# Scores of two key tiles in four PSUM banks, projections in two banks of 512 columns, and weights filled up to 128 x 128

**Profile.** One profiled execution on the slowest core, in us unless ns is written; L12 is line 12 of the kernel. 1 busy time (PEld: TensorE's weight loads), 2 busy tenths in 40 slices (PEclk: granted clock), 3 DMA queues, 4 the chain that ended last, 5 costly groups with the idle time before them and its releaser, 6 DMA issues.

```text
span 2092.7 us, 51830 instructions; the slowest of 8 cores (2061.1 to 2092.7 us)
## 1 busy us (share of the span) xinstructions
PE 1889.4 (90%) x18404; PEld 1169.0 (56%) x18404; DVE 1071.4 (51%) x2027; ACT 966.8 (46%) x1693; POOL 887.6 (42%) x1011
## 2 busy tenths in 40 slices
PE   1699989778679989999999999999999999999997
PEld 0365656555446655665656665555566566565443
DVE  3454554666666656455454533665533333333365
ACT  1244445434342115655655555443455555555750
POOL 1112212655633885665666444444344444444000
PEclk9687989988889999999999999999999999999685
DMA  9866694876943564443543213343321221100133
GB/s 176 160 99 100 119 143 67 163 141 145 153 118 57 104 123 95 83 91 82 93 88 75 42 29 57 95 112 100 106 37 29 34 37 29 34 11 24 41 123 140
DMA packets 280988, 186.01 MB, mean 89 GB/s; under 512 B 227042, under 2 KB 255844, under 8 KB 280740
## 3 DMA queue, kind: packets, MB, share of 16 engines
q1 hardware_dynamic: 204436, 137.86, 27.4%
q0 software_dynamic: 76304, 44.83, 16.6%
HBM read 151.98 MB, written 41.94 MB: 93 GB/s over the span
## 4 chain that ended last, share of the span: by engine, by line
PE 73%; DVE 10%; issue 5%; DMA 5%; POOL 4%; ACT 2%; SPq 1%; DVEq 0%; POOLq 0%; ACTq 0%
PE PJ L752 36%; PE U L799 8%; PE PJ L629 7%; PE S L788 6%; PE PJ L638 4%; PE PJ L815 3%; PE RB L788 3%; DVE Mf L918 2%; PE PJ L825 2%; DMA xs<-x 2%; DVE st L849 1%; DMA xn<-hi 1%; DVE sd L884 1%; PE PJ L763 1%; POOL lo L526 1%
## 5 line engine op out<-in xcount | busy, mean ns | idle before, releaser
L752 PE MATMUL PJ<-wF,xn 128*128 128x320 bf16 x6144 | 926.8, 300 | 10.4 <-DVE x1s L1122 6.3
L1054 DVE TENSOR_TENSOR prod<-PJ,gatesf 128x320 bf16<-128x320 f32 x768 | 373.6, 491 | 630.4 <-PE PJ L752 625.3
L752 PEld LDWEIGHTS PJ<-wF,xn 128*128 128x128 bf16 x6144 | 567.1, 98 | 223.9 <-issue 25.3
L1286 ACT ACTIVATE P<-S,bias 128x512 bf16<-128x512 f32 x683 | 448.0, 685 | 358.2 <-PE S L788 181.0
L542 POOL TENSOR_TENSOR acc<-prod 128x256 f32<-128x256 bf16 x192 | 142.4, 742 | 508.9 <-DVE prod L1054 507.2
L629 PE MATMUL PJ<-xn,wB 128*128 128x512 bf16 x1024 | 274.4, 423 | 81.2 <-DMA xn<-hi 62.9
L1286 ACT ACTIVATE P<-RB,bias 128x512 bf16<-128x512 f32 x341 | 233.4, 685 | 193.3 <-PE S L788 175.7
L788 PE MATMUL S<-qT,kT 64*128 64x512 bf16 x683 | 210.8, 397 | 17.5 <-POOL va L556 10.1
L799 PEld LDWEIGHTS U<-va,P 128*128 128x128 bf16 x4096 | 158.4, 99 | 121.3 <-issue 120.2
L799 PE MATMUL U<-va,P 128*128 128x65 bf16 x4096 | 219.6, 197 | 2.0 <-DVE oall L1093 2.0
L629 PEld LDWEIGHTS PJ<-xn,wB 128*128 128x128 bf16 x1024 | 101.3, 106 | 212.5 <-issue 146.4
(11 more groups left out here) (98 smaller groups left out, 2004.0 us busy)
## 6 DMA issues: line engine op xcount, KB each, us to landing
xs<-x SPq DMA_DIRECT2D x64, 512.0 KB, 4.7
wF<-Wkv POOLq DMA_DIRECT2D x16, 1280.0 KB, 9.9
x1d<-xs SPq DMA_DIRECT2D x32, 512.0 KB, 4.3
x1s<-x1d SPq DMA_DIRECT2D x32, 512.0 KB, 3.5
y<-x1s SPq DMA_DIRECT2D x32, 512.0 KB, 2.6
wB<-Wqkv POOLq DMA_DIRECT2D x48, 256.0 KB, 9.0
wF<-Wq POOLq DMA_DIRECT2D x8, 1280.0 KB, 10.6
rd<-rst SPq DMA_DIRECT2D x64, 128.0 KB, 2.3
```

The costliest lines, as they stand in the source:

```text
L752: mm = te.matmul(ps[:, 0:320], xn[b][:, a * T + t * 128:a * T + (t + 1) * 128], wF[kind][:, a * 640 + hh * 320:a * 640 + (hh + 1) * 320], ...
L1054: v.tensor_tensor(out=prod[gc % 3][:, k % 2 * 640:(k % 2 + 1) * 640].rearrange("p (e j) -> p e j", e=EF)[:, :, hh * 64:hh * 64 + 64], in0= ...
L1286: sc.activation(out=P[e % 4][hh][:, :], in_=SR[(2 * k + hh) % 3][:, :], func=AF.Exp, bias=bias[:, 2 * (p % 2) + hh:2 * (p % 2) + hh + 1], ...
```

**Starting point.**

| what | value |
|---|---|
| time, median of 3 runs | 2079.3 us (2076.29 to 2080.46) |
| profiled execution, its time | 2094.2 us |
| its slowest core's span | 2092.7 us (cores 2061.1 to 2092.7) |
| TensorE busy | 1889.4 us, 90% |
| VectorE, ScalarE, GpSimd busy | 1071.4, 966.8, 887.6 us |
| TensorE's share of the chain that ended last | 73% |
| projection matmuls (L752) | 6144, 926.8 us busy |
| score matmuls (L788) | 1024, 210.8 + 135.7 us busy |
| matmuls with v (L799) | 4096, 219.6 us busy |
| output stage (L815, L825) | 192 and 768 matmuls |

**Task.**

```python
# x: (16, 2048, 1024); two residual layers
x = x + retention(layernorm(x))      # 16 heads of 64, decay mask, group norm over heads
h = layernorm(x)                     # below: 8 heads H, 5 experts E, DH = 64
ss, sd = sigmoid(h @ Ws), sigmoid(h @ Wd)            # (b, t, H, E)
ms, md = topk_mask(ss, 3), topk_mask(sd, 3)
q5 = (h @ Wq).reshape(b, t, H, E, DH)
k5, v5 = split((h @ Wkv).reshape(b, t, 2, H, E, DH))
q = einsum('bthed,bthe->bhtd', q5, sd * md)          # gated sum over the experts
k = einsum('bthed,bthe->bhtd', k5, ss * ms)
v = einsum('bthed,bthe->bhtd', v5, ss * ms)
attn = softmax(einsum('bhid,bhjd->bhij', q * DH ** -0.5, k))
o = einsum('bhij,bhjd->bihd', attn, v)
x = x + einsum('bthem,bthe->btm', (o @ Wo).reshape(b, t, H, E, 1024), md)
```

**Patch.**

- A projection chunk is a full bank of 512 columns, and five chunks make four token tiles. A tile's 640 columns are cut at the bank's end, so an accumulation has 512, 384, 256 or 128 columns. VectorE evicts each piece by itself.
- From the first `att` on, the projections' ring has two banks; the third, PJ[2], becomes a fourth bank for scores.
- In an even `att` step the scores of two key tiles are made, four matmuls in a row; in an odd step the 16 matmuls with v of the two tiles before.
- `e2`, the third block of `zT` and `wo`, and `zprod` are filled up with zeros, so that these weights are 128 x 128.
- `run` steps through 60 chunks of a pair where it had 96 halves, and `out` and `prep` are woven in by new counts; VectorE gates `zprod` in two halves.

```diff
 MARGIN = 1.01
+CHUNKS = (
+    ((0, 0, 512),),
+    ((0, 512, 640), (1, 0, 384)),
+    ((1, 384, 640), (2, 0, 256)),
+    ((2, 256, 640), (3, 0, 128)),
+    ((3, 128, 640),),
...
-    e2 = np.zeros((128, 2), np.float32)
+    e2 = np.zeros((128, 128), np.float32)
...
     rest("proj", 0)
     for A in range(NPAIR):
-        for i in range(96):
+        for i in range(60):
...
                 step("proj", A + 1)
-            while done < (i + 1) * 66 // 96:
+            while done < (i + 1) * 66 // 60:
                 step("att", A)
-                if A % NPF == NPF - 1 and done >= 19 and done % 4 == 3:
+                if A % NPF == NPF - 1 and done >= 19 and (done - 19) % 4 != 3:
                     step("out", A // NPF)
                 done += 1
-            if A < NPF - 1 and i % 3 == 2:
+            if A < NPF - 1 and i % 2 == 1:
                 step("prep", 1)
-            if A == NPF and i % 4 == 3:
+            if A == NPF and i % 10 != 9:
                 step("out", 0)
         if later:
             rest("proj", A + 1)
...
-                zprod = [sb(p5, f"zp{i}", [128, 8 * 320], BF16) for i in range(2)]
+                zprod = [sb(p5, f"zp{i}", [128, 8 * 320 + 64], BF16) for i in range(2)]
...
-        SR = [SP_[0], SP_[1], RB]
+        SR = [SP_[0], SP_[1], RB, PJ[2]]
...
-        def pj_ring():
+        def pj_ring(width):
+
             n = 0
             while True:
-                yield n + 1, PJ[n % 3]
+                yield n + 1, PJ[n % width[0]]
                 n += 1
...
-                    pr = prod[gc % 3].ap().rearrange("p (k e h j) -> p k e h j", k=2, e=EF, h=2)
+                    pr = prod[gc % 3].ap().rearrange("p (k h e j) -> p k h e j", k=2, e=EF, h=2)
...
             holder = [None, None, None]
 
-            def bank(signal):
-
-                k = n_pj[0] % 3
+            def bank(signal, reads=1):
+
+                k = n_pj[0] % width[0]
                 if holder[k] is not None:
                     te.wait_ge(s[holder[k][0]], holder[k][1])
                 n_pj[0] += 1
-                filled[signal] = filled.get(signal, 0) + 1
+                filled[signal] = filled.get(signal, 0) + reads
                 holder[k] = (signal, filled[signal])
                 return PJ[k]
...
@@ -742,30 +754,31 @@
             def proj(A):
                 b = A // NPF
 
-                def half(k, hh):
-                    kind, w = k // 16, k // 4 % 4
-                    t = w * 4 + k % 4
-                    if hh == 0 and k % 16 == 0:
+                def chunk(r, c):
+                    kind, w = r // 4, r % 4
+                    if w == 0 and c == 0:
                         te.wait_ge(s[f"wF{kind}"], 16 * (A + 1))
-                    ps = bank("gt")
-                    for a in range(NCT):
-                        mm = te.matmul(ps[:, 0:320], xn[b][:, a * T + t * 128:a * T + (t + 1) * 128],
-                                       wF[kind][:, a * 640 + hh * 320:a * 640 + (hh + 1) * 320], start=(a == 0),
-                                       stop=(a == NCT - 1))
+                    ps = bank("gt", len(CHUNKS[c]))
+                    o = 0
+                    for i, c0, c1 in CHUNKS[c]:
+                        t = w * 4 + i
+                        for a in range(NCT):
+                            mm = te.matmul(ps[:, o:o + c1 - c0], xn[b][:, a * T + t * 128:a * T + (t + 1) * 128],
+                                           wF[kind][:, a * 640 + c0:a * 640 + c1], start=(a == 0), stop=(a == NCT - 1))
+                        o += c1 - c0
                     mm.then_inc(s["pj"], 1)
 
-                for k in range(48):
-                    half(k, 0)
-                    yield
-                    half(k, 1)
-                    if k % 4 == 1 and 9 <= k <= 37:
-                        te.wait_ge(s["sq"], A * 8 + (k - 9) // 4 + 1)
-                        te.matmul(bank("mx")[0:2, :], e2[:, :], sq[:, :], start=True, stop=True).then_inc(s["pj"], 1)
-                    if k == 41:
-                        te.wait_ge(s["gd"], A + 1)
-                        te.matmul(bank("bc")[:, 0:2], two[:, 0:128], nm[:, 14:16], start=True,
-                                  stop=True).then_inc(s["pj"], 1)
-                    yield
+                for r in range(12):
+                    for c in range(5):
+                        chunk(r, c)
+                        if c == 1 and 2 <= r <= 9:
+                            te.wait_ge(s["sq"], A * 8 + r - 1)
+                            te.matmul(bank("mx")[:, :], e2[:, :], sq[:, :], start=True, stop=True).then_inc(s["pj"], 1)
+                        if r == 10 and c == 2:
+                            te.wait_ge(s["gd"], A + 1)
+                            te.matmul(bank("bc")[:, 0:2], two[:, 0:128], nm[:, 14:16], start=True,
+                                      stop=True).then_inc(s["pj"], 1)
+                        yield
 
             def att(A):
...
+                    te.wait_ge(s[holder[2][0]], holder[2][1])
+                    width[0] = 2
                 for e in range(66):
-                    if e < 64:
-                        ib, j = e // 16, e % 16
+                    for f in ((e, e + 1) if e % 2 == 0 and e < 64 else ()):
+                        ib, j = f // 16, f % 16
                         for hh in range(2):
-                            si = (A * 64 + e) * 2 + hh
-                            if si >= 3:
-                                te.wait_ge(s["ex"], si - 2)
-                            te.matmul(SR[si % 3][:, :], kt_[hh * 64:hh * 64 + 64, j * 128:(j + 1) * 128],
+                            si = (A * 64 + f) * 2 + hh
+                            if si >= 4:
+                                te.wait_ge(s["ex"], si - 3)
+                            te.matmul(SR[si % 4][:, :], kt_[hh * 64:hh * 64 + 64, j * 128:(j + 1) * 128],
                                       qt[hh * 64:hh * 64 + 64, ib * 512:(ib + 1) * 512], start=True,
                                       stop=True).then_inc(s["sg"], 1)
-                    if e >= 2:
-                        f = e - 2
+                    for f in ((e - 3, e - 2) if e % 2 == 1 and e >= 3 else ()):
                         ib, j = f // 16, f % 16
...
                 te.wait_ge(s["wo"], 48)
+                te.wait_ge(s["woz"], 1)
                 for i in range(NT + 2):
-                    if i >= 2:
-                        te.wait_ge(s["ze"], b * 16 + i - 1)
-                        for half in range(2):
+                    for half in range(2):
+                        if i >= 2:
+                            if half == 0:
+                                te.wait_ge(s["ze"], b * 16 + i - 1)
                             ps = bank("yv")
                             for c in range(3):
-                                n = 128 if c < 2 else 64
-                                mm = te.matmul(ps[:, :], zT[i % 2][0:n, c * 128:(c + 1) * 128],
-                                               wo[0:n, c * 1024 + half * 512:c * 1024 + (half + 1) * 512], start=(c == 0),
+                                mm = te.matmul(ps[:, :], zT[i % 2][:, c * 128:(c + 1) * 128],
+                                               wo[:, c * 1024 + half * 512:c * 1024 + (half + 1) * 512], start=(c == 0),
                                                stop=(c == 2))
                             mm.then_inc(s["pj"], 1)
+                        yield
                     if 1 <= i <= NT:
-                        te.wait_ge(s["zp"], b * 16 + i)
+                        te.wait_ge(s["zp"], 2 * (b * 16 + i))
                         ps = bank("ze")
                         for c in range(3):
-                            n = 128 if c < 2 else 64
                             for h in range(8):
-                                mm = te.matmul(ps[0:n, c * 128:(c + 1) * 128],
-                                               zprod[(i - 1) % 2][:, h * 320 + c * 128:h * 320 + c * 128 + n],
+                                mm = te.matmul(ps[:, c * 128:(c + 1) * 128],
+                                               zprod[(i - 1) % 2][:, h * 320 + c * 128:h * 320 + (c + 1) * 128],
                                                identb[:, :], start=(h == 0), stop=(h == 7))
                         mm.then_inc(s["pj"], 1)
...
                     v.wait_ge(s["gat"], 8)
-                for k in range(48):
-                    kind, w = k // 16, k // 4 % 4
-                    t = w * 4 + k % 4
-                    gc = A * 24 + k // 2
-                    for hh in range(2):
+                for r in range(12):
+                    kind, w = r // 4, r % 4
+                    for c in range(5):
                         n, ps = next(ring)
                         v.wait_ge(s["pj"], n)
-                        if hh == 0 and k % 2 == 0 and gc >= 3:
-                            v.wait_ge(s["su"], gc - 2)
-                        c0 = t * 80 + (40 if kind == 0 else 0) + (2 * p + hh) * EF
```

(144 more changed lines are left out.)

85 lines of the change are left out of this document (26 added, 59 removed), and 2 rows, old and new, of the table SEMS.

**Effect.** New time over old: 0.9687, so faster.

The changed kernel took 2011.09 us (median of 4 runs, 2008.53 to 2030.92), the kernel before 2079.88 us beside it: a ratio of 0.9687, with a 95% interval of 0.9638 to 0.9737. By that ratio it is 65 us faster.

A forecast was written before the change was run, and what follows sets the result against it. The prediction took TensorE to bound the kernel where the change acts. Gains of 29 us against 19 us of waits made 10 us less, taken as 17 because waits may be partly hidden: 2062 us, range 2032 to 2088 us.

The forecast's parts named there:

- The finer weave of the output stage: Output stage woven in by parts of a tile: the prediction names no term and no size for it.
- TensorE bounds the stretch: From 1200 to 1400 us TensorE is busy 195.91 of 200 us, VectorE 99.08, so savings on TensorE count.
- Pairing at 0.08 us for each passage: Score matmuls: two pairs back to back pay the half-row form's 0.08 us once, 256 x 0.08, about 21 us less.
- Projections unchanged: Projection matmuls: same work, 64 matmuls per four token tiles and the same columns, cut otherwise; about nothing expected.
- Two projection banks cost 19 us of waits: Projections with two banks: 56 waits of about 0.2 us for VectorE, 11 us; its other work perhaps 8 us.
- The rival, every chunk waiting 0.1 us and a time of 2092 us: Each of 420 two-bank projection chunks waits 0.1 us for VectorE: 42 us more, about 2092 us; chance of slower 0.17.
- Padding: Zero-filled weights: the maximum's matmul from 0.31 to perhaps 0.24 us, 64 times, 5 us less; output stage perhaps 3 us less.

**Why the prediction was wrong.**

The forecast was 2062 us with a range of 2032 to 2088 us. The way was right, faster, but the gain was 65 us and not 17, and the largest part of it was not in the sum.

The main cause of the measured outcome: the output stage was woven in thirds of a tile instead of whole tiles. This alone, with VectorE's gating in two halves that belongs to it, put into the kernel before, made it 31 us faster (ratio to the kernel before 0.9849, 0.9814 to 0.9885). 21 of the 31 us lie in the last pair, which has no projections left, and 9 in the two other pairs with an output stage. In the last pair TensorE and ScalarE wait for each other by turns: a whole tile kept TensorE from making scores for 3.27 us, ScalarE stood still for 2.78 us of a round of four key tiles, and its waits in that pair fell from 44.7 to 22.2 us when the tile was cut. The second cause is the pairing of the scores: taking it alone out of the changed kernel cost 27 us (ratios 0.9817 against 0.9687). The intervals do not settle which of the two is the larger. The third is the padding, about 10 us (0.9735 against 0.9687); for the whole time the intervals do not set it clear of nothing, but 8 us of it show in the same two pairs on every core. Weave and pairing add to 58 of the 65 us; they were measured in different surroundings, so they need not add up exactly.

- **The finer weave of the output stage, put at nothing: this step failed.** The forecast added up 29 us of gains (scores, the maximum's matmul, the padded output stage) and 19 us of waits. The weave stood in the diff and got no term, and no reason was given. It was worth 31 us. It was passed over because "TensorE bounds the stretch" was read from the middle of the kernel, where TensorE is 98% busy (195.91 of 200 us), and the last pair was not looked at. Of that pair's 151.8 us ScalarE waited 44.7 us for scores. The chain that ended last runs there 72% over TensorE's instructions and 5% over ScalarE's exponentials: TensorE is busy, but with a tile that it could do later, while ScalarE has nothing to do. The weave also kept the two projection banks from being costly: with whole tiles again in the changed kernel, 42 us were lost, 32 of them in pairs 3 and 4, where TensorE then waited 17.7 us for VectorE's addition ahead of the transposes.
- **Pairing at 0.08 us for each passage (from 128-row weights to the 64-row scores and back), 21 us: right in kind, too small a price, nearly right in sum.** The sum counted only what the scores' own interval showed, 0.32 us less one pass at 0.46 ns a column. The passage also lengthens the matmul before it: of the sixteen matmuls of 320 columns from 1304.32 us on, the last starts at 1306.36 and the score behind it at 1306.59, 0.23 us, where the others take 0.136 us each. The 0.46 ns was read from eight matmuls whose last is lengthened in the same way, ahead of the maximum's two-column matmul. With one 64-row matmul put into each of 480 chunks and nothing else, the kernel took 81 us more, 0.17 us for a passage in and out, twice the price that was taken. For the 224 passages that pairing saves in pairs 0 to 6 this makes 38 us. There 32 us were measured, and in the last pair pairing cost 6.5 us (126.3 against 119.8 us). That 21 comes near 27 is luck: the price was half of the real one, and what pairing cost in the last pair and in waits for evictions took the difference back. The Trainium skill, page "TensorEngine Tiling (Array Packing)", section "Key Properties", says that a change of the tiling mode drains TensorE; the traces here agree, with 0.17 us for a change and back.
- **Projections unchanged: right.** Chunks of 512 columns took 1.75 us each, 0.43 ns a column; sixteen matmuls of 320 columns before took 2.27 us (1304.32 to 1306.59), 0.44 ns a column, of which 0.10 us are the passage at their end. With chunks, weave and padding but no pairing, and the banks as before, the pairs without an output stage were no faster than before.
- **Two projection banks cost 19 us of waits: right in size.** TensorE's wait for the eviction of projections rose from 3.6 to 23.3 us on core 4. 48 of its 52 waits, 21.7 us, are where they were expected, at the first chunk behind the maximum's matmul, as in the timeline of TensorE after:

```profile
1605.80 1.91 PE L766 MATMUL PJ<-wF,xn 128*128 128x128 bf16 x16
1607.55 0.38 PE L776 MATMUL PJ<-sq,e 128*128 128x512 bf16 x1
...
1608.72 1.91 PE L766 MATMUL PJ<-wF,xn 128*128 128x256 bf16 x16 [0.25 <-DVE prod L1071]
```

With pairing undone and the same two banks these waits were 9.8 us, so they belong to two banks and pairing together. What they cost in time was not measured beside pairing.

- **The rival, every chunk waiting 0.1 us and a time of 2092 us: did not happen.** 52 waits are seen on that core, not one for each of 420 chunks.
- **Padding:** the forecast had 5 us for the maximum's matmul and 3 us for the output stage. Measured are 10 us with a wide interval. They lie in the output stage, which was put too small: three Wo matmuls took 0.66 us padded and 0.85 us unpadded, since a third block of 64 rows is a passage in and out too. The 5 us for the maximum's matmul do not show: the five pairs without an output stage took 1 us more unpadded on core 4.

**What to carry to other kernels.**

Read the limit stage by stage, and look for the stage in which work that was a filler beside a bound engine becomes a plug in front of another: a filler step should be shorter than the work that the fed engine has in its buffers (here 3.27 us of output stage stood against three banks of exponentials of 0.69 us each, and ScalarE waited 2.78 us). A high busy share does not show this: TensorE was busy 27.60 of 30 us in such a stretch. On TensorE, group matmuls by the number of rows that they use, or fill weights up with zeros: a single 64-row matmul among 128-row ones cost 0.17 us here. And price every line of a diff, the lines that only reorder work too.

**What the runs showed of the hardware.**

- Two score matmuls on different halves of the rows run at one time (both start at 1301.67 us before, and 0.32 us later the next kind starts), while a passage between 64 and 128 rows stops the loading of weights ahead of their matmul: pauses of 0.42 and 0.23 us around a single 64-row load, against loads that begin 0.22 us ahead of their matmul where the rows stay 128. The Trainium skill, page "TensorE: Matmul & The Clock Gate", section "Part 3: Packing small matmuls — row/col tiling", says in its list that weight loads overlap running matmuls only when the row group differs; the paragraph ahead of that list also names a background weight buffer as a way to load ahead. For weights of 128 rows the traces here differ from the list: the load at 1602.88 us runs beside a matmul on the same 128 rows, and the measurement decides.
- In the last pair the clock that TensorE was granted stood at 0.50, the lower level, for the first 20 us, after TensorE had waited 3.88 us for GpSimd's v tile; with the weave alone it was low there too (0.52 from 1900 to 1920 us). With whole tiles it fell again later (0.83 on the mean from 1959 to 1989 us); with the weave alone it held the upper level from 1950 to 1980 us, on all eight cores. Busy time of all engines in stretches of the last pair on core 4, before and then with the weave alone (the clock is the third number from the end):

```profile
1909.00:1929.00 20.00, 19.18 (x134) 8.75 (x134) 0.00 (x0) 17.61 (x30) 0.00 (x0) 0.50 0.00 1
...
1959.00:1989.00 30.00, 27.60 (x239) 13.48 (x238) 18.04 (x22) 17.16 (x29) 0.00 (x0) 0.83 0.34 121
```

```profile
1950.00:1980.00 30.00, 28.65 (x345) 15.95 (x346) 24.25 (x35) 24.74 (x40) 0.00 (x0) 1.00 0.50 176
```

Part of the weave's 21 us in that pair is thus likely clock. From the timelines at the upper level, a round of four key tiles and one output tile took 7.51 us before (1951.06 to 1958.57) and 6.16 us with the weave (1955.67 to 1961.83). As an estimate, that is 16 us for twelve rounds, and the rest of the 21 us, some 5 us, goes with the clock. Why the clock fell in one and not in the other was not tried.
